# Small attention: parity-masked keys and 32-row score tiles in place of one masked key copy for each head, with extra matmuls in front of groups

## The chip, the core and the metric

The kernel runs on one core of a Trainium2 chip. A core has five engines with a program each: TensorE (PE in the profile, its weight loads apart as PEld), VectorE (DVE), ScalarE (ACT), GpSimd (POOL) and SyncE (SP, here only for transfers). They meet by semaphores. The metric is the device time of one execution in microseconds, lower is better; the kernel is given as the median of several runs.

## The reference

Four layers of a transformer-like model on x of shape (4, 256, 256), each an attention-like part and a feed-forward part. The change touches one routine that serves two of them, a causal attention with 16 heads of 16 features (the queries and keys of the first also turned by position), over sequences of 256 tokens:

```python
# q, k, v: (sequence, 256 tokens, 16 heads, 16 features)
scores = einsum("bqhd,bkhd->bhqk", q, k) * 16 ** -0.5
scores = where(causal, scores, -inf)
out = einsum("bhqk,bkhd->bqhd", softmax(scores), v)
x = x + out @ wo          # with a gate in the last layer
```

## The kernel before

Everything stays in the core's memory; `build` runs the layers one after the other. Tokens are worked in two halves of 512 (two sequences of 256). `small_attention(layer, h)` is called four times: for layer 0 and layer 3, each for half 0 and half 1. Each call is a phase of its own with a barrier at its end, in which every engine has its own block of code, and these blocks are the order of the work; only semaphores tie them together.

Float32 products are made of three matmuls in a faster format: an operand is split into a rounded high part and the rest (QKH and QKL for queries and keys, KMH and KML for masked keys), and `mm3` adds high by high (L80), high by low (L81) and low by high (L82).

A phase first normalises and transposes its input, computes queries and keys feature by feature (two tiles of 128 features each, eight heads to a tile; ORDER has the key tiles first), and the values V. Then comes a loop over NG = 16 groups. A group n is one sequence j (n // 8) and one pair of heads hp (n % 8): 256 queries by 256 keys for two heads, cut into query tile 1 (128 queries by 256 keys) and query tile 0 (128 queries by 128 keys, since the rest is masked).

A head fills only 16 of the 128 rows of a feature tile. So that a matmul over all 128 rows gives one head's scores, the keys are copied with all other heads' rows at zero: 16 heads for each of two sequences, 32 copies of 256 columns in each of KMH (by GpSimd, L730) and KML (by ScalarE, L848). The copies of the second sequence overwrite those of the first, when the scores that read them are done.

TensorE's order in the loop is written by hand: with `scores(0)` and `scores(1)` issued ahead, step n is: wait for the exponentials of group n (`ex`) and for the last copy out of the transposed tile (`pts`, n-1); six transposes of E (L815); `scores(n+2)`; `values(n-1)`. `scores` has three matmuls of 512 columns (both heads by 256 keys) and a mask matmul of 256 columns in bfloat16 (L787), then the same with 256 columns for query tile 0. `values` has six products of 17 columns (L802; each shows as two matmuls in the trace). VectorE does `shift(n+1)`: two maxima (L922, L923) and two subtractions (L927, L930) from the score banks into E, then `outputs(n-2)`: a reciprocal (L938) and a scaling (L940). ScalarE does `exps(n+1)` (L864), copies group n's transposed tile out (L875), then the masked copies for group n+4.

`warm(pe, n)` (L203) issues n matmuls of 512 columns on constants, whose result nobody reads; before the change they stand only where TensorE would wait at the start of a phase.

## Time and profile before

| | us |
|---|---|
| median of 3 runs | 1455.02 |
| lowest, highest | 1439.54, 1466.43 |
| the profiled execution | 1439.96 |
| its span in the trace | 1438.2 |
| mean granted clock of TensorE | 0.886 |

The profile is of one execution. "Busy" on PE counts the time that matmuls are in flight; since they are pipelined, a record's duration is longer than its distance to the next start, and it is distances between starts that add up to time. PEld are the loads of the stationary operand, which overlap the matmuls. The granted clock is 1.00 at 2.4 GHz and 0.50 at 1.2 GHz. "idle before <-releaser" says how long an engine waited before a group of instructions and what ended the wait. A form such as 128*64 after MATMUL is rows by columns of the array that the instruction uses.

### The profile page before, as it was taken

To read this page: it belongs to the slowest core of one execution; us is meant where nothing else is said; L and a number is where in the kernel's file an instruction comes from. 1 tells how busy PE (TensorE), PEld (TensorE's weight loads), DVE (VectorE), ACT (ScalarE), POOL (GpSimd) and SP (SyncE) were. 2 spreads that over 40 slices of the span, in tenths; PEclk is the share of its full clock that TensorE was granted. 3 is DMA by queue.
4 is the path that set the end of the run, shared out by engine and by line. 5 is a ranking of instruction groups with operands and counts; after the bars stand their busy time and mean duration, and the time that the engine had idled before them with its cause. 6 is when DMAs were issued, how large, how long until landed. Compare 5 with 4: busy or idle time off the path is not lost. (4 is left out here: it accounts for less than half of the span.)

```text
span 1438.2 us, 19822 instructions
## 1 busy us (share of the span) xinstructions
PE 1167.0 (81%) x7196; PEld 987.9 (69%) x7196; DVE 820.2 (57%) x2036; ACT 622.0 (43%) x1159; POOL 225.7 (16%) x252
## 2 busy tenths in 40 slices
PE   6959859869989899989699799725297998979888
PEld 3647647647957778878599689624175786858777
DVE  2366867667547465444476476455554655654544
ACT  3345846735526444434244144211063645623433
POOL 0000000004023032433000000000032403023332
PEclk9979968879979889989899999956599999979999
DMA  9200000000000022322000000000031000012222
GB/s 364 76 1 1 1 0 1 1 1 1 1 0 1 9 93 79 103 77 78 1 1 1 1 1 1 5 0 4 0 111 37 1 1 1 2 65 77 90 83 75
DMA packets 19280, 52.05 MB, mean 36 GB/s; under 512 B 3440, under 2 KB 5744, under 8 KB 19056
## 3 DMA queue, kind: packets, MB, share of 16 engines
q1 hardware_dynamic: 19184, 50.79, 10.9%
q8 instruction: 58, 0.95, 0.3%
q14 instruction: 38, 0.31, 0.1%
HBM read 49.73 MB, written 1.05 MB: 35 GB/s over the span
## 5 line engine op out<-in xcount | busy, mean ns | idle before, releaser
L1028 POOL TENSOR_TENSOR p_WML<-p_raw,p_WMH 128x768 fp32r<-128x768 f32 (+1 forms) x78 | 135.4, 1738 | 256.3 <-ACT p_WMH L1130 250.6
L203 PE MATMUL PS<-onesb,identb 128*128 128x512 bf16 x276 | 88.6, 465 | 50.6 <-PEq L163 36.8
L1188 ACT ACTIVATE p_AHI<-p_A 128x512 fp32r<-128x512 f32 x78 | 49.1, 629 | 177.4 <-DVE p_A L1329 177.3
L189 POOL TENSOR_SCALAR rstds<-mvs 128x4 f32<-128x4 f32 x16 | 3.7, 230 | 726.5 <-DVE mvs L184 249.7
L1329 DVE TENSOR_TENSOR p_A<-p_A,PS 128x512 f32<-128x512 f32 x62 | 42.6, 688 | 108.6 <-PE PS L1084 108.3
L1333 DVE TENSOR_TENSOR p_ALO<-p_A,p_AHI 128x512 fp32r<-128x512 f32 x78 | 61.9, 793 | 67.3 <-ACT p_AHI L1188 65.2
L80 PE MATMUL PS<-p_WMH,p_AHI 128*128 128x256 f32 x312 | 89.8, 288 | 12.8 <-DVE XS L1299 9.4
L802 PEld LDWEIGHTS PS<-p_V,p_PTS 128*128 128x128 f32 x768 | 94.8, 199 | 0.0
L802 PE MATMUL PS<-p_V,p_PTS 128*128 128x17 f32 x768 | 93.7, 262 | 0.0
L81 PE MATMUL PS<-p_WML,p_AHI 128*128 128x256 f32 x312 | 88.9, 285 | 0.0
L82 PE MATMUL PS<-p_WMH,p_ALO 128*128 128x256 f32 x312 | 88.8, 285 | 0.0
L203 PEld LDWEIGHTS PS<-onesb,identb 128*128 128x128 bf16 x276 | 29.0, 116 | 87.0 <-issue 55.9
L864 ACT ACTIVATE p_E<-p_E 128x768 f32<-128x768 f32 x64 | 54.1, 845 | 69.2 <-DVE p_E L930 69.2
L1130 ACT ACTIVATE p_WMH<-p_raw 128x896 fp32r<-128x896 f32 (+1 forms) x78 | 70.2, 901 | 26.0 <-PE PS L82 20.0
L730 POOL TENSOR_SCALAR p_KMH<-p_QKH,CP 128x256 fp32r<-128x256 f32 x128 | 63.6, 516 | 96.6 <-PE PS L787 51.6
L922 DVE TENSOR_REDUCE p_mx<-PS 128x2 f32<-128x512 f32 x64 | 44.2, 691 | 54.9 <-PE PS L787 54.9
L80 PEld LDWEIGHTS PS<-p_WMH,p_AHI 128*128 128x128 f32 x312 | 60.7, 195 | 18.5 <-issue 10.6
L80 PE MATMUL PS<-HH,p_WMH 128*128 128x512 f32 x140 | 61.8, 442 | 10.5 <-POOL p_WML L1028 4.8
L491 PEld LDWEIGHTS PS<-p_FT,p_PTS 128*128 128x128 f32 x512 | 64.9, 206 | 0.0
L491 PE MATMUL PS<-p_FT,p_PTS 128*128 128x33 f32 x512 | 64.2, 284 | 0.0
L815 PE MATMUL PS<-CP,p_E 128*128 128x128 f32 x384 | 54.7, 279 | 10.3 <-ACT p_E L864 6.4
L81 PEld LDWEIGHTS PS<-p_WML,p_AHI 128*128 128x128 f32 x312 | 60.6, 194 | 3.5
(353 smaller groups left out, 3329.7 us busy)
## 6 DMA issues: line engine op xcount, KB each, us to landing
p_raw<-in_moe SPq DMA_DIRECT2D x62, 448.0 KB, 3.2
p_fr<-in_fold SPq DMA_DIRECT2D x16, 512.0 KB, 7.9
p_raw<-in_ffn SPq DMA_DIRECT2D x16, 320.0 KB, 2.9
p_raw<-in_wpack SPq DMA_DIRECT2D x8, 416.0 KB, 8.4
CP<-in_consts SPq DMA_DIRECT2D x1, 1720.0 KB, 12.4
XS<-in_x SPq DMA_DIRECT2D x1, 1024.0 KB, 15.2
out<-XS SPq DMA_DIRECT2D x8, 128.0 KB, 2.5
p_ctr<-in_ctxT SPq DMA_DIRECT2D x1, 512.0 KB, 15.8
```

The lines of the kernel that those rows point to most:

```text
L80: pe.matmul(out, left[0], right[0], start=first, stop=False, skip_group_check=skip)
L81: pe.matmul(out, left[0], right[1], start=False, stop=False, skip_group_check=skip)
L82: return pe.matmul(out, left[1], right[0], start=False, stop=last, skip_group_check=skip)
L203: pe.matmul(PS[:, bank, :], identb[:, :], onesb[:, :].unsqueeze(1).broadcast_to([P, 4, P]), start=True, stop=True)
L491: m = pe.matmul(PS[:, 6 + n % 2, hh * 33:hh * 33 + 33], PTS[:, n % 2, hh // 2, hh % 2, mt, :], FT[:, 2 * (t // 2) + mt, 4 * hg + hh, :], s ...
L730: g.tensor_scalar(KMH[:, hd, :], QKH[:, 2 + hd // 8, j * S:(j + 1) * S].bitcast(F32), mask[:, hd % 8:hd % 8 + 1], 1.0, ALU.mult, ALU.mult) ...
L802: m = pe.matmul(PS[:, 6 + n % 2, at:at + HD + 1], PTS[:, n % 2, hh, c * P:c * P + P], V[:, 2 * j + kt, 2 * hp + hh, :], start=(kt == 0), s ...
L815: m = pe.transpose(PS[:, 4 + hh, c * P:c * P + P], E[:, n % 2, at:at + P], ident)
L864: act.activation(E[:, n % 2, :], E[:, n % 2, :], ACT.Exp, scale=scale).then_inc(s["ex"], 1)
L1028: g.tensor_tensor(WML[:, n % RING, :], raw[:, n % RAW, 0:SEL], WMH[:, n % RING, 0:SEL].bitcast(F32), ALU.subtract).then_inc(s["w_lo"], 1)
L1130: act.activation(WMH[:, n % RING, :], raw[:, n % RAW, :], ACT.Copy).then_inc(s["w_hi"], 1)
L1333: v.tensor_tensor(ALO[:, n % 3, :], A[:, b, :], AHI[:, n % 3, :].bitcast(F32), ALU.subtract).then_inc(s["a_lo"], 1)
```

## The change

The keys are masked by parity instead of by head. A block of 32 rows of a feature tile holds two heads, an even and an odd one. KMH and KML now hold each key tile twice, once with the odd heads' rows at zero and once with the even ones', over both sequences: four copies of 512 columns each on GpSimd and on ScalarE, all made before the loop, and no copies in the loop.

`scores` then takes 32 rows at a time: a matmul reads rows r to r+31 of the queries and of one parity copy, which gives one head. The two heads of a group now lie in neighbouring blocks of 32 rows (`heads_of`), and each has its own bank: 256 columns for query tile 1, then 128 columns for query tile 0. That makes twelve matmuls, alternating between the two blocks, and then four mask matmuls of 128 columns over all 128 rows. E, the maxima and the outputs follow the new layout with the same number of elements.

Two kinds of `warm` matmuls are added: twelve in front of the transposes of group 0 and again of group 1, and one in front of the value products of every group.

```diff
@@ -72,6 +72,8 @@
     "split": 8,
     "weights": 4,
     "elu": 4,
+    "fill": 12,
+    "group": 1,
 }
 
 
@@ -699,8 +701,8 @@
                 HX = XN
                 QKH = ph.sb("QKH", [P, 4, TOK], F32R)
                 QKL = ph.sb("QKL", [P, 4, TOK], F32R)
-                KMH = ph.sb("KMH", [P, NH, S], F32R)
-                KML = ph.sb("KML", [P, NH, S], F32R)
+                KMH = ph.sb("KMH", [P, 2, 2, TOK], F32R)
+                KML = ph.sb("KML", [P, 2, 2, TOK], F32R)
...
@@ -711,7 +713,11 @@
                 RB = PTS[:, :, :, :].rearrange("p a b c -> p (a b c)")[:, 0:2 * TOK].rearrange("p (a b) -> p a b", a=2)
                 NG = 2 * NH // 2
                 scale = HD ** -0.5
-                mask = const("headmask")
+                mask = const("parity")
+
+                def heads_of(hp):
+
+                    return 8 * (hp // 4) + 4 * (hp % 4 // 2) + hp % 2
                 wo = "o0" if own else "o3"
 
                 ORDER = (2, 3, 0, 1)
@@ -721,14 +727,11 @@
                     def _(g):
                         if own:
                             rms_gpsimd(g, s, h)
-                        g.wait_ge(s["qk_hi"], 2)
-                        for n in range(NG):
-                            j, hp = divmod(n, NH // 2)
-                            if j:
-                                g.wait_ge(s["sc"], hp + 1)
-                            for hd in (2 * hp, 2 * hp + 1):
-                                g.tensor_scalar(KMH[:, hd, :], QKH[:, 2 + hd // 8, j * S:(j + 1) * S].bitcast(F32),
-                                                mask[:, hd % 8:hd % 8 + 1], 1.0, ALU.mult, ALU.mult).then_inc(s["km_hi"], 1)
+                        for c in range(KC):
+                            g.wait_ge(s["qk_hi"], c + 1)
+                            for e in range(2):
+                                g.tensor_scalar(KMH[:, c, e, :], QKH[:, 2 + c, :].bitcast(F32),
+                                                mask[:, e:e + 1], 1.0, ALU.mult, ALU.mult).then_inc(s["km_hi"], 1)
                         if own:
                             rms_gpsimd(g, s, h, "rms2_sq", "rms2_eps", "rms2_rstd")
                         else:
@@ -774,18 +777,24 @@
 
                             j, hp = divmod(n, NH // 2)
                             b = 1 - n % 2
-                            pe.wait_ge(s["km_hi"], 2 * (n + 1))
-                            pe.wait_ge(s["km_lo"], 2 * (n + 1))
+                            c, e = hp // 4, hp % 2
+                            pe.wait_ge(s["km_hi"], 2 * (c + 1))
+                            pe.wait_ge(s["km_lo"], 2 * (c + 1))
                             if n >= 2:
                                 pe.wait_ge(s["sub"], 2 * (n - 1))
                             for qt in (1, 0):
                                 nk = P * (qt + 1)
                                 q0 = j * S + qt * P
-                                o = PS[:, 2 * b + 1 - qt, 0:2 * nk].rearrange("p (h k) -> p h k", h=2)
-                                mm3(pe, o, pair(QKH, QKL, slice(None), hp // 4, slice(q0, q0 + P)),
-                                    pair(KMH, KML, slice(None), slice(2 * hp, 2 * hp + 2), slice(0, nk)), True, False, skip=True)
-                                m = pe.matmul(o[:, :, nk - P:nk], identb[:, :], causalb[:, :].unsqueeze(1).broadcast_to([P, 2, P]),
-                                              start=False, stop=True, skip_group_check=True)
+                                at = slice(0, S) if qt else slice(S, S + P)
+                                for left, right, first in ((QKH, KMH, True), (QKH, KML, False), (QKL, KMH, False)):
+                                    for hh in range(2):
+                                        r = 32 * (2 * (hp % 4 // 2) + hh)
+                                        pe.matmul(PS[:, 2 * b + hh, at], left[r:r + 32, c, q0:q0 + P], right[r:r + 32, c, e, j * S:j * S + nk],
+                                                  start=first and qt == 1, stop=False, skip_group_check=True)
+                            for hh in range(2):
+                                for lo in (P, S):
+                                    m = pe.matmul(PS[:, 2 * b + hh, lo:lo + P], identb[:, :], causalb[:, :],
+                                                  start=False, stop=True, skip_group_check=True)
                             m.then_inc(s["sc"], 1)
 
                         def values(n):
@@ -794,24 +803,28 @@
                             pe.wait_ge(s["pts"], n + 1)
                             if n >= 2:
                                 pe.wait_ge(s["o_c"], n - 1)
+                            warm(pe, WARM["group"], bank=6 + n % 2)
                             for hh in range(2):
                                 for qt in range(2):
                                     at = (2 * qt + hh) * (HD + 1)
                                     for kt in range(qt + 1):
                                         c = kt if qt else 2
                                         m = pe.matmul(PS[:, 6 + n % 2, at:at + HD + 1], PTS[:, n % 2, hh, c * P:c * P + P],
-                                                      V[:, 2 * j + kt, 2 * hp + hh, :], start=(kt == 0), stop=(kt == qt))
+                                                      V[:, 2 * j + kt, heads_of(hp) + 2 * hh, :], start=(kt == 0), stop=(kt == qt))
                             m.then_inc(s["pv"], 1)
 
                         scores(0)
                         pe.wait_ge(s["v_c"], TT)
                         scores(1)
                         for n in range(NG):
+                            if n < 2:
+                                warm(pe, WARM["fill"])
                             pe.wait_ge(s["ex"], n + 1)
                             if n >= 1:
                                 pe.wait_ge(s["pts"], n)
                             for hh in range(2):
-                                for c, at in enumerate((hh * S, hh * S + P, 512 + hh * P)):
+                                for c in range(3):
+                                    at = 384 * hh + c * P
                                     m = pe.transpose(PS[:, 4 + hh, c * P:c * P + P], E[:, n % 2, at:at + P], ident)
                             m.then_inc(s["pt"], 1)
                             if n + 2 < NG:
@@ -838,20 +851,16 @@
                             split_scalar(act, s["tr_hi"], s["tr_done"], scale=const("ln1"))
                         else:
                             split_scalar(act, s["tr_hi"], s["tr_done"])
-                        def masks(n):
-
-                            j, hp = divmod(n, NH // 2)
-                            act.wait_ge(s["qk_lo"], 2)
-                            if j:
-                                act.wait_ge(s["sc"], hp + 1)
-                            for hd in (2 * hp, 2 * hp + 1):
-                                act.activation(KML[:, hd, :], QKL[:, 2 + hd // 8, j * S:(j + 1) * S].bitcast(F32), ACT.Copy,
-                                               scale=mask[:, hd % 8:hd % 8 + 1]).then_inc(s["km_lo"], 1)
+                        def masks(c):
+
+                            act.wait_ge(s["qk_lo"], c + 1)
+                            for e in range(2):
+                                act.activation(KML[:, c, e, :], QKL[:, 2 + c, :].bitcast(F32), ACT.Copy,
+                                               scale=mask[:, e:e + 1]).then_inc(s["km_lo"], 1)
 
                         for p, i in enumerate(ORDER):
-                            if p == 3:
-                                masks(0)
-                                masks(1)
+                            if p >= 2:
+                                masks(p - 2)
                             if own:
                                 act.wait_ge(s["q_sum"], p + 1)
                                 act.activation(QKH[:, i, :], RA[:, p % 2, :], ACT.Copy).then_inc(s["qk_hi"], 1)
@@ -863,8 +872,6 @@
                             act.wait_ge(s["sub"], 2 * (n + 1))
                             act.activation(E[:, n % 2, :], E[:, n % 2, :], ACT.Exp, scale=scale).then_inc(s["ex"], 1)
 
-                        masks(2)
-                        masks(3)
                         exps(0)
                         for n in range(NG):
                             if n + 1 < NG:
@@ -873,8 +880,6 @@
                             if n >= 2:
                                 act.wait_ge(s["pv"], n - 1)
                             act.activation(PTS[:, n % 2], PS[:, 4:6, 0:384], ACT.Copy).then_inc(s["pts"], 1)
-                            if n + 4 < NG:
-                                masks(n + 4)
                         split_scalar(act, s["hi2"], s["tr2"])
                         if own:
                             rms_scalar(act, s, h, XN, s["res"], RA[:, 0, 0:C], "rms2_sq")
@@ -917,17 +922,18 @@
 
...
-                            q1 = PS[:, 2 * (1 - b), :].rearrange("p (h k) -> p h k", h=2)
-                            q0 = PS[:, 2 * (1 - b) + 1, 0:256].rearrange("p (h k) -> p h k", h=2)
+                            q1 = PS[:, 2 * (1 - b):2 * (1 - b) + 2, 0:S]
+                            q0 = PS[:, 2 * (1 - b):2 * (1 - b) + 2, S:S + P]
+                            e = E[:, b, :].rearrange("p (h k) -> p h k", h=2)
                             v.tensor_reduce(mx[:, b, 0:2], q1, AX.X, ALU.max).then_inc(s["mxd"], 1)
                             v.tensor_reduce(mx[:, b, 2:4], q0, AX.X, ALU.max).then_inc(s["mxd"], 1)
                             if n >= 2:
                                 v.wait_ge(s["pt"], n - 1)
                             v.wait_ge(s["mxd"], 2 * n + 1)
-                            v.tensor_tensor(E[:, b, 0:512].rearrange("p (h k) -> p h k", h=2), q1,
+                            v.tensor_tensor(e[:, :, 0:S], q1,
                                             mx[:, b, 0:2].unsqueeze(2).broadcast_to([P, 2, S]), ALU.subtract).then_inc(s["sub"], 1)
                             v.wait_ge(s["mxd"], 2 * n + 2)
-                            v.tensor_tensor(E[:, b, 512:768].rearrange("p (h k) -> p h k", h=2), q0,
+                            v.tensor_tensor(e[:, :, S:S + P], q0,
                                             mx[:, b, 2:4].unsqueeze(2).broadcast_to([P, 2, P]), ALU.subtract).then_inc(s["sub"], 1)
 
                         def outputs(n):
@@ -937,7 +943,7 @@
                             o = PS[:, 6 + b, 0:4 * (HD + 1)].rearrange("p (a d) -> p a d", a=4)
                             v.reciprocal(rin[:, b, :], o[:, :, HD]).then_inc(s["rec"], 1)
                             v.wait_ge(s["rec"], n + 1)
-                            v.tensor_tensor(CTX[:, 2 * j:2 * j + 2, 2 * hp:2 * hp + 2, :],
+                            v.tensor_tensor(CTX[:, 2 * j:2 * j + 2, heads_of(hp):heads_of(hp) + 3:2, :],
                                             o[:, :, 0:HD].rearrange("p (q h) d -> p q h d", q=2),
                                             rin[:, b, :].rearrange("p (q h) -> p q h", q=2).unsqueeze(3).broadcast_to([P, 2, 2, HD]),
                                             ALU.mult).then_inc(s["o_c"], 1)
...
```

TensorE in the middle of the loop of the first phase, one step: before the change, from the transposes of group 3 (E into PS) over the scores of group 5 (QKH/QKL by KMH/KML, then the mask from causalb and identb) to the values of group 2 (V by PTS).

```order
L815 MATMUL PS<-CP,p_E 128x128 x6
L80 MATMUL PS<-p_KMH,p_QKH 128x512
L81 MATMUL PS<-p_KML,p_QKH 128x512
L82 MATMUL PS<-p_KMH,p_QKL 128x512
L787 MATMUL PS<-causalb,identb 128x2x128
L80 MATMUL PS<-p_KMH,p_QKH 128x256
L81 MATMUL PS<-p_KML,p_QKH 128x256
L82 MATMUL PS<-p_KMH,p_QKL 128x256
L787 MATMUL PS<-causalb,identb 128x256
L802 MATMUL PS<-p_V,p_PTS 128x17 x6
```

The same step of the changed kernel, whose lines are numbered 2 to 13 higher:

```order
L828 MATMUL PS<-CP,p_E 128x128 x6
L792 MATMUL PS<-p_KMH,p_QKH 128x256 x2
L792 MATMUL PS<-p_KML,p_QKH 128x256 x2
L792 MATMUL PS<-p_KMH,p_QKL 128x256 x2
L792 MATMUL PS<-p_KMH,p_QKH 128x128 x2
L792 MATMUL PS<-p_KML,p_QKH 128x128 x2
L792 MATMUL PS<-p_KMH,p_QKL 128x128 x2
L796 MATMUL PS<-causalb,identb 128x128 x4
L205 MATMUL PS<-onesb,identb 128x512
L812 MATMUL PS<-p_V,p_PTS 128x17 x6
```

Six matmuls over 128 rows became twelve over 32 rows (each row here stands for the two of a pair), two masks became four at the end of the batch, and one matmul on constants stands ahead of the values.

TensorE at the start of the loop, before the change, from the last mask matmul of group 1 to the end of the scores of group 2 and the next transposes:

```order
L787 MATMUL PS<-causalb,identb 128x256
L815 MATMUL PS<-CP,p_E 128x128 x6
L80 MATMUL PS<-p_KMH,p_QKH 128x512
L81 MATMUL PS<-p_KML,p_QKH 128x512
L82 MATMUL PS<-p_KMH,p_QKL 128x512
L787 MATMUL PS<-causalb,identb 128x2x128
L80 MATMUL PS<-p_KMH,p_QKH 128x256
L81 MATMUL PS<-p_KML,p_QKH 128x256
L82 MATMUL PS<-p_KMH,p_QKL 128x256
L787 MATMUL PS<-causalb,identb 128x256
L815 MATMUL PS<-CP,p_E 128x128 x6
```

And in the changed kernel:

```order
L796 MATMUL PS<-causalb,identb 128x128 x4
L205 MATMUL PS<-onesb,identb 128x512 x12
L828 MATMUL PS<-CP,p_E 128x128 x6
L792 MATMUL PS<-p_KMH,p_QKH 128x256 x2
L792 MATMUL PS<-p_KML,p_QKH 128x256 x2
L792 MATMUL PS<-p_KMH,p_QKL 128x256 x2
L792 MATMUL PS<-p_KMH,p_QKH 128x128 x2
L792 MATMUL PS<-p_KML,p_QKH 128x128 x2
L792 MATMUL PS<-p_KMH,p_QKL 128x128 x2
L796 MATMUL PS<-causalb,identb 128x128 x4
L205 MATMUL PS<-onesb,identb 128x512 x12
L828 MATMUL PS<-CP,p_E 128x128 x6
```

Twelve matmuls of 512 columns now stand ahead of the first and of the second set of transposes; they wait for nothing.

ScalarE in the first phase, with its waits: the last rows ahead of the loop and its first two steps, before the change (L848 are masked copies, L857 the last high part, L864 the exponentials, L875 the copy out).

```order
L848 ACTIVATE p_KML<-p_QKL,CP 128x256 [waits p4_qk_lo]
L848 ACTIVATE p_KML<-p_QKL,CP 128x256
L848 ACTIVATE p_KML<-p_QKL,CP 128x256 [waits p4_qk_lo]
L848 ACTIVATE p_KML<-p_QKL,CP 128x256
L864 ACTIVATE p_E<-p_E 128x768 [waits p4_sub] x2
L875 ACTIVATE p_PTS<-PS 128x768 [waits p4_pt]
L848 ACTIVATE p_KML<-p_QKL,CP 128x256 [waits p4_qk_lo]
L848 ACTIVATE p_KML<-p_QKL,CP 128x256
L864 ACTIVATE p_E<-p_E 128x768 [waits p4_sub]
L875 ACTIVATE p_PTS<-PS 128x768 [waits p4_pt]
```

And in the changed kernel:

```order
L866 ACTIVATE p_QKH<-p_E 128x512 [waits p4_q_sum]
L858 ACTIVATE p_KML<-p_QKL,CP 128x512 [waits p4_qk_lo]
L858 ACTIVATE p_KML<-p_QKL,CP 128x512
L866 ACTIVATE p_QKH<-p_E 128x512 [waits p4_q_sum]
L873 ACTIVATE p_E<-p_E 128x768 [waits p4_sub] x2
L882 ACTIVATE p_PTS<-PS 128x768 [waits p4_pt]
L873 ACTIVATE p_E<-p_E 128x768 [waits p4_sub]
L882 ACTIVATE p_PTS<-PS 128x768 [waits p4_pt]
```

The copies have left the loop; the last of them stand ahead of the last high part.

## Rows read from the trace of the kernel before

**Rows 1.** Page, costliest groups: VectorE's first maximum of a group, over all phases.

```profile
L922 DVE TENSOR_REDUCE p_mx<-PS 128x2 f32<-128x512 f32 x64 | 44.2, 691 | 54.9 <-PE PS L787 54.9
```

**Rows 2.** Busy time by stage: window, length, engines (count), PEclk, DMA share, GB/s.

```profile
339.00:386.00 47.00, 44.94 (x353) 39.13 (x352) 33.05 (x85) 31.78 (x53) 8.86 (x20) 1.00 0.01 1
...
1205.00:1252.00 47.00, 44.94 (x355) 39.20 (x353) 33.19 (x85) 31.96 (x53) 8.64 (x19) 1.00 0.01 1
390.00:403.70 13.70, 11.06 (x52) 10.58 (x51) 2.95 (x8) 2.51 (x6) 0.00 (x0) 0.50 0.01 1
```

**Rows 3.** Instructions in order of time, PE, one step: start, us, what, idle before.

```profile
369.44 1.41 PE L802 MATMUL PS<-p_V,p_PTS 128*128 128x17 f32 x12
370.70 0.85 PE L815 MATMUL PS<-CP,p_E 128*128 128x128 f32 x6
371.31 0.48 PE L80 MATMUL PS<-p_KMH,p_QKH 128*128 128x512 f32 x1
371.62 0.39 PE L81 MATMUL PS<-p_KML,p_QKH 128*128 128x512 f32 x1
...
372.34 0.28 PE L81 MATMUL PS<-p_KML,p_QKH 128*128 128x256 f32 x1
...
372.57 0.28 PE L787 MATMUL PS<-causalb,identb 128*128 128x256 bf16 x1
372.69 0.52 PE L802 MATMUL PS<-p_V,p_PTS 128*128 128x17 f32 x4
```

**Rows 4.** The same view, VectorE and ScalarE behind these scores, then PE again.

```profile
372.89 0.69 DVE L922 TENSOR_REDUCE p_mx<-PS 128x2 f32<-128x512 f32 x1 [0.95 <-PE PS L787]
...
374.43 0.42 DVE L930 TENSOR_TENSOR p_E<-PS,p_mx 128x256 f32<-128x256 f32 x1
374.88 0.84 ACT L864 ACTIVATE p_E<-p_E 128x768 f32<-128x768 f32 x1 [0.92 <-DVE p_E L930]
375.63 0.79 ACT L875 ACTIVATE p_PTS<-PS 128x768 f32<-128x768 f32 x1
377.21 0.63 PE L815 MATMUL PS<-CP,p_E 128*128 128x128 f32 x4
```

**Rows 5.** The same view, PE at the start of the first loop.

```profile
337.54 0.50 PE L80 MATMUL PS<-p_KMH,p_QKH 128*128 128x512 f32 x1 [1.32 <-DVE p_QKL L897]
...
340.15 0.28 PE L787 MATMUL PS<-causalb,identb 128*128 128x256 bf16 x1
342.02 0.87 PE L815 MATMUL PS<-CP,p_E 128*128 128x128 f32 x6 [1.59 <-ACT p_E L864]
...
343.92 0.28 PE L787 MATMUL PS<-causalb,identb 128*128 128x256 bf16 x1
344.67 0.52 PE L815 MATMUL PS<-CP,p_E 128*128 128x128 f32 x3 [0.47 <-ACT p_PTS L875]
```

**Rows 6.** The same view, PE: warm matmuls ahead of the first phase's products.

```profile
319.54 1.89 PE L203 MATMUL PS<-onesb,identb 128*128 128x512 bf16 x8
```

**Rows 7.** The same view, PE and PEld in the set-up, where forms of 64 rows or columns occur.

```profile
50.78 1.11 PE L342 MATMUL PS<-p_m2s,p_fr 128*128 128x64 f32 x4
51.83 0.69 PE L344 MATMUL PS<-p_fr 128*64 128x256 f32 x1
51.83 0.69 PE L324 MATMUL PS<-p_fr 128*64 128x128 f32 x2
...
52.87 0.69 PE L325 MATMUL PS<-p_fr 64*64 64x128 f32 x2
...
51.83 0.18 PEld L344 LDWEIGHTS PS<-p_fr 128*64 128x64 f32 x1
51.83 0.18 PEld L324 LDWEIGHTS PS<-p_fr 128*64 128x64 f32 x1
```

**Rows 8.** The same view, PE: the last two groups' values in the second and first phase.

```profile
485.52 2.75 PE L802 MATMUL PS<-p_V,p_PTS 128*128 128x17 f32 x24
...
390.45 5.14 PE L802 MATMUL PS<-p_V,p_PTS 128*128 128x17 f32 x24
```

More of the change, by code:

```diff
@@ L45 @@
 CCOLS = [
-    ("ident", P), ("causal", P), ("headmask", 8), ("halfmask", 2), ("tri", P),
+    ("ident", P), ("causal", P), ("parity", 2), ("halfmask", 2), ("tri", P),
     ("ropec", S), ("ropes", S), ("kvc", 2 * DC), ("kvs", 2 * DC), ("lower", NE * NE), ("upper", NE * NE),
@@ L1926, in _layout @@
         "ident": np.eye(P), "causal": np.where(feat[None, :] > feat[:, None], MASKED, 0.0),
-        "headmask": (feat[:, None] // 16 == np.arange(8)[None, :]),
+        "parity": (feat[:, None] // 16 % 2 == np.arange(2)[None, :]),
         "halfmask": (feat[:, None] // 64 == np.arange(2)[None, :]),
```

## The prediction

> **What bounds the kernel now.** I first looked at where VectorE waits, since it reads every score tile. Over the four phases its first maximum of a group waited 54.9 us, nearly all for the mask matmul that closes a score batch [rows 1]. So the loops wait for TensorE. Busy time by stage agrees: in 47.0 us of a loop PE is busy 44.9, VectorE 33 and ScalarE 32, at full granted clock, in the fourth phase as in the first [rows 2]. The timeline of one step shows why: PE never rests. Values take from 369.44 to 370.70, 1.26 us; transposes to 371.31, 0.61; the scores to 372.69, 1.38. The sum is 3.25, and two steps later the transposes start at 377.21, 6.51 after 370.70, so a step is 3.25 us [rows 3, 4]. Behind the scores lies a chain through VectorE and ScalarE that must be back within two steps. It ends with the copy out at 375.63 + 0.79 = 376.42, and the transposes that need it begin at 377.21 [rows 4]. It has 0.79 us to spare in 6.51, so even a very fast PE could bring a step to about (6.51 - 0.79) / 2 = 2.86 us and no lower. I therefore cost the change on PE's program, 64 steps in all (16 groups, four phases), at the profiled execution's 1439.96 us.
>
> **The scores.** First the pieces of the old batch. Two matmuls of 256 columns at the end take from 372.34 to 372.57, 0.115 us each; the closing mask, 256 columns, takes 0.12 until the values start. Two masks are 0.24, so the six products are 1.38 - 0.24 = 1.14 us [rows 3].
>
> The new batch has twelve products over 32 rows. What matters is whether the two of a pair, which lie in different rows of the array and write different banks, run side by side. No row of this trace has a 32-row tile. The nearest is the set-up: L344 and L324 use two different halves of the array's columns, and both their loads and both their matmuls begin at 51.83 [rows 7]. Two tiles can thus load and run at once, and going from one tile to another of the same form cost no gap there. I take this for row blocks too. A pair then costs one matmul: 0.12 for 256 columns. For 128 columns the load is the floor: the value products have only 17 columns and still come 1.26 / 12 = 0.105 apart [rows 3]. Six pairs: 3 x 0.12 + 3 x 0.11 = 0.69 us. Bounds: from 0.54 (3 x 0.12 + 3 x 0.06, if a load of 32 rows were short and only columns counted) to 1.38 (no overlap: 6 x 0.12 + 6 x 0.11).
>
> The Trainium skill ("TensorE: Matmul & The Clock Gate", Part 3) says that matmuls in distinct row groups run concurrently, each further one starting about 4 ns later. By that rule the six pairs would be 0.69 + 6 x 0.004 = 0.71 us, an estimate from that page; no run here shows a 32-row tile yet, only the column halves, which agree.
>
> The masks become four of 128 columns: 4 x 0.06 = 0.24, as before, taking half of the 0.12 for half the columns. Bound above: 0.105 each, if loads set the pace, 0.18 more.
>
> **The switches of form.** This speaks against the change. In the set-up the four L342 (128 rows, 128 columns of the array) last 1.11 us with a record of about 0.42, so they start 0.23 apart and the last at 51.47. The next form starts at 51.83, 0.36 later: 0.13 late. The first matmul of a new form then holds its successor back: the two L325 are 0.69 - 0.42 = 0.27 apart, 0.04 more than 0.23 [rows 7]. A switch costs 0.17. That was at half clock, as the pace of 0.21 to 0.23 a load shows: the values of two groups, 24 matmuls, took 5.14 us at half clock and 2.75 at full [rows 8]. At full clock the tail to be emptied is the record of 512 columns less their streaming, 0.39 - 2 x 0.115 = 0.16, against 0.42 - 0.21 = 0.21 at half, so little shorter; I keep 0.17. A group now has two switches, into 32 rows after the transposes and out before the masks: 0.34 us. Bounds: 0, and 0.4.
>
> The Trainium skill ("TensorEngine Tiling (Array Packing)", Key Properties) states that changing the tiling mode drains the engine while changing only the tile does not. The set-up rows agree on both. Had every change of row block been a switch, twelve in a group, the loop would cost 10 x 0.17 x 64 = 109 us more.
>
> **The matmul ahead of the values.** Eight such took 1.89 us; with a record of 0.39, that of a 512-column matmul [rows 3], they start (1.89 - 0.39) / 7 = 0.214 apart [rows 6]. It stands in PE's order with nothing to hide it: 0.21 in every group.
>
> A new step is 0.61 + 1.26 + 0.21 + 0.69 + 0.24 + 0.34 = 3.35 us, 0.10 more than 3.25 and still above the chain's 2.86. Over 64 groups: **+6.4 us**.
>
> **The twelve in front of two groups.** 12 x 0.214 = 2.57 us each. In the first loop PE ended the scores of group 1 at 340.15 + 0.12 = 340.27 and waited for the exponentials until 342.02. Twelve matmuls reach to 342.84: 0.82 beyond the cover. The scores of group 2 ended at 343.92 + 0.12 = 344.04, and PE waited until 344.67, 0.63 us; there the twelve stick out by 1.94 [rows 5]. Since the loop is PE's from there on, nothing takes this back: 2.76 a phase, **+11.0 us** over four. Queued behind these matmuls are the transposes, and ScalarE's copy out and VectorE wait for those.
>
> **The copies.** GpSimd's and ScalarE's copies leave the loop. In it ScalarE waited 0.92 us for VectorE in each group anyway and had time for them [rows 4]; the gain is zero. The loop's first score matmul waited for the split queries from VectorE, not for a copy [rows 5], and 8 copies of 256 columns on ScalarE become 4 of 512 there. A pair now stands ahead of the third high part; at 0.84 for 768 columns [rows 4] it takes at most 2 x 0.84 = 1.7 us, and VectorE's split of that part comes later by no more. I take 0. VectorE's and the exponentials' sizes do not change: 0.
>
> **Sum.** 6.4 + 11.0 = 17.4 us: the profiled execution would go from 1439.96 to 1457.4. The median of the runs shown is 15 us above that execution; with the same addition it gives 1455.0 + 17.4 = **1472 us**.
>
> **Rivals.**
> *The pairs do not overlap* (one load at a time). The six pairs cost 1.38, not 0.69: 0.69 x 64 = 44 us more, 1516 us. For it: every full-width load in the trace keeps its distance of 0.105. Against it: the two halves that load together [rows 7]. 0.15.
>
> *The clock falls in the loops.* In the loops it was granted fully, and it fell to 0.50 behind the first when the matmuls thinned out [rows 2]. A 32-row matmul uses a quarter of the array, and the switches leave gaps. A group at half clock costs about 3.3 more (the values alone 5.14 / 2 = 2.57 instead of 1.26 [rows 8]). With a quarter of the groups cold: 16 x 3.3 = 53, 1525 us; four cold groups are enough to reach 2%. Against it: PE stays as full as before, and the added matmuls are long. 0.09.
>
> *Faster: the chain becomes the bound.* If a switch at full clock is free and a short load suffices, PE's step is 0.61 + 1.26 + 0.21 + 0.54 + 0.24 = 2.86, the chain's floor. That saves 0.39 x 64 = 25, less 11 for the twelves: 14 us, 1441 us. The turning point is a gain of 11 / 64 = 0.17 a group, a step of 3.08: the two switches together must cost under 0.07. For it: no switch at full clock is in the trace. 0.16. The Trainium skill (first page named, LDWEIGHTS) says that a load goes by columns, not rows, so that a 32-row load is no shorter; that speaks against half of this rival.
>
> **How the numbers follow.** My forecast, pairs overlap and switches cost as in the set-up, has 0.60, with its own range 1457 to 1483. 2% is 29 us, about what a measurement of this kernel can tell from no change. Slower by more: the first two rivals, 0.24, and the upper end of my own case (switches at 0.2, masks at the load's pace, 0.09), 0.33. Faster by more would need the fast rival and more, for example the clock holding through the tails of two phases, where it fell in one and not in another (2.4 us each [rows 8]): 0.06. Same: 0.61. The range goes from the middle of the fast rival, 1446, to the first slow one, 1517.
>
> **What would show it.** In the changed profile a step of the loop should be 3.35 us, counted from transposes to transposes. Pairs right: the two matmuls of a pair start within some 10 ns; wrong: 0.11 apart. Switches right: about 0.17 between the last transpose and the first 32-row matmul, and before the first mask, beyond their usual distance. The twelves right: PE waits for nothing in front of the first two sets of transposes, and the second set starts about 4.5 us after the first, where it was 344.67 - 342.02 = 2.65 [rows 5]. I am wrong above all if the granted clock in a loop is below 1.00, or if VectorE's first maximum no longer waits for PE.

## The result

The changed kernel is 1.2% slower: 1459.8 us (median of 20 runs) against 1443.0 for the kernel before (20 runs), a ratio of 1.0119 with a 95% interval of 1.0094 to 1.0145. On 1443 that is 17.2 us, between 13.6 and 20.9. The forecast was 17.4 us more and a time within 2%. The absolute 1472 was set on the 1455 of the first three runs of the kernel before; over twenty that kernel has 1443.0, 12 us lower, and the changed one lies 12 us under the 1472. Every ratio here is to the kernel before as timed in the same session (its median was 1443 to 1458 us from session to session), and it leaves out, of each kernel, the executions more than 1.5% above its fastest.

The profiled execution of the changed kernel has a span of 1471.6 us. Of the 33.4 us over the span before, 16.0 had passed before the first of the four loops began (the first maximum of group 0 is at 355.15, before the change at 339.14), where TensorE's clock differs from run to run: up to there it was at half for 136.5 us, before the change for 92.2. Two later runs whose code is the same up to that point (eight and none, eight and six, below) began their first loops at 354.92 and 340.13. So I compare the loops themselves, from VectorE's first maximum of group 0 to that of group 15: 46.77 us in each before, and 51.66, 51.74, 50.05 and 50.04 now. The sum is 16.4 us more, close to the 17.2 of the timed runs.

The page, VectorE's first maximum and the added matmuls (columns as in [rows 1]):

```profile
L205 PE MATMUL PS<-onesb,identb 128*128 128x512 bf16 x436 | 145.6, 462 | 48.9 <-PEq L165 37.0
...
L928 DVE TENSOR_REDUCE p_mx<-PS 128x2 f32<-128x512 f32 x64 | 44.2, 691 | 70.0 <-PE PS L796 70.0
```

The maximum still waits for the mask matmul that closes a batch, and 15 us longer than in [rows 1]: TensorE is still the bound. The 160 more matmuls on constants (436 against 276) are the 96 in front of the first two groups and the 64 single ones.

Instructions in order of time, PE, one step of the first loop, which answers to [rows 3]:

```profile
380.22 1.41 PE L812 MATMUL PS<-p_V,p_PTS 128*128 128x17 f32 x12
381.47 0.85 PE L828 MATMUL PS<-CP,p_E 128*128 128x128 f32 x6
382.26 0.38 PE L792 MATMUL PS<-p_KMH,p_QKH 32*128 32x256 f32 x2
382.48 0.28 PE L792 MATMUL PS<-p_KML,p_QKH 32*128 32x256 f32 x2
382.60 0.28 PE L792 MATMUL PS<-p_KMH,p_QKL 32*128 32x256 f32 x2
382.71 0.22 PE L792 MATMUL PS<-p_KMH,p_QKH 32*128 32x128 f32 x2
382.77 0.28 PE L792 MATMUL PS<-p_KML,p_QKH 32*128 32x128 f32 x2
382.88 0.28 PE L792 MATMUL PS<-p_KMH,p_QKL 32*128 32x128 f32 x2
383.09 0.40 PE L796 MATMUL PS<-causalb,identb 128*128 128x128 bf16 x4
383.32 0.38 PE L205 MATMUL PS<-onesb,identb 128*128 128x512 bf16 x1
383.54 0.63 PE L812 MATMUL PS<-p_V,p_PTS 128*128 128x17 f32 x5
```

Each row of L792 is a pair, and two matmuls together last 0.38 or 0.28 us, as long as one alone: they run side by side (in the trace the second starts 3 to 8 ns after the first). From values to values the step is 383.54 - 380.22 = 3.32 us. It splits into values 1.25, transposes and the first switch 0.79, the twelve 32-row matmuls and the second switch 0.83, masks 0.23, the single matmul 0.22.

Granted clock and busy time in a loop, for three of them (columns as in [rows 2]), and the three microseconds ahead of the first of them:

```profile
359.10:410.00 50.90, 50.90 (x513) 45.07 (x512) 31.41 (x82) 22.92 (x30) 0.00 (x0) 1.00 0.01 2
461.50:516.00 54.50, 54.38 (x544) 48.72 (x542) 32.23 (x86) 23.33 (x30) 0.00 (x0) 1.00 0.01 1
1155.00:1206.00 51.00, 51.00 (x515) 45.13 (x513) 32.93 (x86) 23.50 (x31) 0.00 (x0) 1.00 0.01 1
...
355.70:359.10 3.40, 3.40 (x20) 1.85 (x17) 3.26 (x8) 0.95 (x2) 0.00 (x0) 0.51 0.02 5
```

ScalarE does 9 us less in a loop and GpSimd nothing, and neither makes a step shorter. The last row is new: at the start of the first loop the clock fell for 3.4 us. It fell at 355.6, within the score batch of group 1, before the twelve in front of group 0 had begun, and it was back before they ended (PE in order of time):

```profile
356.76 3.88 PE L205 MATMUL PS<-onesb,identb 128*128 128x512 bf16 x12
```

At full clock twelve of them last 2.75 us.

VectorE's first maxima at the start of the first and of the third loop:

```profile
355.15 0.69 DVE L928 TENSOR_REDUCE p_mx<-PS 128x2 f32<-128x512 f32 x1
...
362.49 0.69 DVE L928 TENSOR_REDUCE p_mx<-PS 128x2 f32<-128x512 f32 x1 [3.54 <-PE PS L796]
...
366.90 0.69 DVE L928 TENSOR_REDUCE p_mx<-PS 128x2 f32<-128x512 f32 x1 [2.46 <-PE PS L796]
...
1152.72 0.69 DVE L928 TENSOR_REDUCE p_mx<-PS 128x2 f32<-128x512 f32 x1
...
1162.87 0.69 DVE L928 TENSOR_REDUCE p_mx<-PS 128x2 f32<-128x512 f32 x1 [2.46 <-PE PS L796]
```

From group 0's maximum to group 3's it took 7.72 us before in every loop, and takes 10.15 in the third and 11.75 in the first. The 1.6 us between these two are what the 3.4 us at half clock cost. Over the twelve steps from there to group 15 a loop loses 12 x 0.07 = 0.85. So of the 16.4 us, 2 x 2.43 + 2 x 4.05 = 13.0 come from the starts of the four loops, and 3.4 from the steps. Of the 13.0, 3.2 are the half clock at the start of the first two loops.

### The profile page after: what moved, and what is told of

It reads as the page before. It is cut to its first block and busy times, and to the rows that moved or that the text cites. A ratio compares the mean times of both kernels' runs of the same rounds, so it can differ in the third digit from the quotient of the medians.

```text
span 1471.6 us, 20910 instructions
## 1 busy us (share of the span) xinstructions
PE 1212.6 (82%) x7868; PEld 1025.1 (70%) x7868; DVE 820.3 (56%) x2036; ACT 580.8 (39%) x1047; POOL 172.8 (12%) x140
## 5 line engine op out<-in xcount | busy, mean ns | idle before, releaser
L205 PE MATMUL PS<-onesb,identb 128*128 128x512 bf16 x436 | 145.6, 462 | 48.9 <-PEq L165 37.0
L205 PEld LDWEIGHTS PS<-onesb,identb 128*128 128x128 bf16 x436 | 47.7, 117 | 100.7 <-issue 67.1
L812 PEld LDWEIGHTS PS<-p_V,p_PTS 128*128 128x128 f32 x768 | 98.2, 196 | 1.9
L493 PEld LDWEIGHTS PS<-p_FT,p_PTS 128*128 128x128 f32 x512 | 76.2, 236 | 0.0
L493 PE MATMUL PS<-p_FT,p_PTS 128*128 128x33 f32 x512 | 75.3, 310 | 0.0
L530 PE MATMUL PS<-CP,p_PR 128*128 128x128 f32 x256 | 48.8, 355 | 19.2 <-ACT p_PR L592 19.2
L530 PEld LDWEIGHTS PS<-CP,p_PR 128*128 128x128 f32 x256 | 42.9, 188 | 29.4 <-issue 27.1
```

What stands on the lines that cost most here:

```text
L205: pe.matmul(PS[:, bank, :], identb[:, :], onesb[:, :].unsqueeze(1).broadcast_to([P, 4, P]), start=True, stop=True)
L493: m = pe.matmul(PS[:, 6 + n % 2, hh * 33:hh * 33 + 33], PTS[:, n % 2, hh // 2, hh % 2, mt, :], FT[:, 2 * (t // 2) + mt, 4 * hg + hh, :], s ...
L530: m = pe.transpose(PS[:, 4 + hh // 2, (hh % 2) * 256 + mt * P:(hh % 2) * 256 + mt * P + P], PR[:, n % 2, hh, mt * P:mt * P + P], ident)
L812: m = pe.matmul(PS[:, 6 + n % 2, at:at + HD + 1], PTS[:, n % 2, hh, c * P:c * P + P], V[:, 2 * j + kt, heads_of(hp) + 2 * hh, :], start=(k ...
```

## Experiments

The theory was that TensorE's program adds up, matmul by matmul, at full clock. The rivals doubted the overlap of the pairs, the price of a switch, and above all that the added matmuls are only work: they might be what keeps the clock.

### Without the twelve

```diff
-    "fill": 12,
+    "fill": 0,
```

> The changed kernel without the twelve matmuls in front of groups 0 and 1; the one in every group stays. Theory (TensorE's program adds up): a step stays 3.32 us, and 2.76 us go from the start of each loop, 11 us in all, so about 6 us over the kernel before (ratio 1.004), and TensorE waits about 1.7 us ahead of the first transposes again. Rival (the twelve keep the clock): without them the granted clock falls in the first groups of a loop, a group costs up to 3.3 us more there, and the time is no lower than the changed kernel's 1.012.

Measured: 1620.5 us, ratio 1.120 (1.113 to 1.128). The rival holds and the theory falls. In all four loops the clock fell within 4 us of the start and stayed at half to the end:

```profile
347.00:430.00 83.00, 83.00 (x477) 75.50 (x476) 32.58 (x82) 23.66 (x29) 0.00 (x0) 0.50 0.00 1
483.00:566.00 83.00, 83.00 (x477) 75.50 (x476) 32.44 (x82) 23.75 (x29) 0.00 (x0) 0.50 0.00 1
1217.00:1300.00 83.00, 83.00 (x477) 75.49 (x478) 33.03 (x82) 23.46 (x29) 0.00 (x0) 0.50 0.00 1
1342.00:1425.00 83.00, 83.00 (x477) 75.50 (x476) 32.82 (x82) 23.40 (x29) 0.00 (x0) 0.50 0.00 1
```

PE shows as busy all the time, and the clock does not come back: 83 us of unbroken matmuls at 0.50. A step takes 6.17 us instead of 3.32. The rival had expected a few cold groups at the start; it is the whole loop.

### Without the single ones, and without both kinds

```diff
-    "group": 1,
+    "group": 0,
```

> The changed kernel without the one matmul in front of each group's values; the twelves stay. Theory: 0.21 us go from each of 64 steps, which become 3.11 us, 14 us in all, so about 3 us over the kernel before (ratio 1.002), at full granted clock in the loops. Rival (it keeps the clock): the granted clock falls to 0.50 within the loops, steps of over 6 us appear, and the time is above the changed kernel's 1.012 ratio.

Measured: 1465.4 us, ratio 1.0106 (1.005 to 1.016), which can't be told from the changed kernel's 1.0119. In the trace the loops hold full clock (two of them after 3.4 us at half, as above) and a step is 3.16 us, 0.16 shorter, not 0.21. The step shows where the rest went (PE in order of time):

```profile
376.80 0.27 PE L792 MATMUL PS<-p_KMH,p_QKL 32*128 32x128 f32 x2
377.00 0.40 PE L796 MATMUL PS<-causalb,identb 128*128 128x128 bf16 x4
377.24 1.46 PE L812 MATMUL PS<-p_V,p_PTS 128*128 128x17 f32 x12
378.55 0.63 PE L828 MATMUL PS<-CP,p_E 128*128 128x128 f32 x4
```

The values now take 1.31 us, 0.06 more. With the single matmul ahead, the second value matmul starts 0.03 us after the first, without it 0.08: the single matmul had covered a load. The four loops add up to 195.8 us against 203.5, so the trace has 8 us of gain; the timed runs, with an interval of 8 us to either side, neither show nor exclude it. For a loop in steady state the single matmul is not needed.

```diff
-    "fill": 12,
-    "group": 1,
+    "fill": 0,
+    "group": 0,
```

> The row tiles and parity masks alone, none of the added matmuls on constants. Theory: step 3.11 us, no time in front of the first groups: 25 us under the changed kernel, 8 us under the kernel before (ratio 0.994). Rival (the clock needs them): granted clock below 1.00 in the loops and a ratio of 1.01 or more. A second rival: each of the two kinds alone is enough for the clock, so that both single removals gain and this one loses.

Measured with neither kind: 1608.2 us, ratio 1.109 (1.103 to 1.115), all loops at half clock, a step 5.85 us:

```profile
405.30 2.68 PE L812 MATMUL PS<-p_V,p_PTS 128*128 128x17 f32 x12
407.82 1.52 PE L828 MATMUL PS<-CP,p_E 128*128 128x128 f32 x6
409.27 0.58 PE L792 MATMUL PS<-p_KMH,p_QKH 32*128 32x256 f32 x2
...
410.74 0.61 PE L796 MATMUL PS<-causalb,identb 128*128 128x128 bf16 x4
411.14 1.19 PE L812 MATMUL PS<-p_V,p_PTS 128*128 128x17 f32 x5
```

Values 2.52, transposes 1.45, the 32-row batch 1.47, masks 0.40: each part nearly twice its length. So the change without any added matmuls loses 11%, and the twelve turn that into 1%.

### The kernel before with the added matmuls

Against the kernel before, the single matmul ahead of the values and the twelve in groups 0 and 1, nothing else:

```diff
+                            warm(pe, WARM["group"], bank=6 + n % 2)
...
+                            if n < 2:
+                                warm(pe, WARM["fill"])
```

> The kernel before with only the added matmuls: twelve in front of groups 0 and 1, one in front of every group's values. Theory: 11 us for the twelves and 0.21 x 64 = 14 us for the single ones, 25 us over the kernel before (ratio 1.017), step 3.47 us. Rival (they are partly hidden, or give clock back in the tails of the phases): under 1.010.

Measured: 1476.0 us, ratio 1.0177 (1.012 to 1.023), as the theory has it (1.017). A step is 3.47 us, and a loop 52.02 us against 46.77 in all four, at full clock: 21 us in the loops, where 25 had been forecast. In the old kernel these matmuls are pure cost. It is the changed kernel that needs the twelve.

### Row blocks in turn

The loop over the two blocks, `hh`, moves from the inside to the outside, so that six matmuls of one block come ahead of six of the other:

```diff
-                            for qt in (1, 0):
...
-                                for left, right, first in ((QKH, KMH, True), (QKH, KML, False), (QKL, KMH, False)):
-                                    for hh in range(2):
+                            for hh in range(2):
+                                for qt in (1, 0):
...
+                                    for left, right, first in ((QKH, KMH, True), (QKH, KML, False), (QKL, KMH, False)):
```

> The changed kernel with the same twelve 32-row matmuls of a group in another order: all six of the first head's row block, then all six of the second's, so that no two that could run side by side stand next to each other but one pair. Theory (the pairs' overlap is worth 0.69 us a group): the step goes from 3.32 to about 4.0 us, 0.69 x 64 = 44 us over the changed kernel, ratio about 1.042 to the kernel before. Rival (the engine works out the overlap whatever the order, or it is worth little): step and time as in the changed kernel, 1.012.

Measured: 1615.0 us, ratio 1.124 (1.114 to 1.134), far over both expectations, because the loops lost the clock after a few groups. While it was full, in a stretch of the third loop, a step was 3.67 us, 0.35 more instead of 0.69 (PE in order of time):

```profile
1224.79 0.38 PE L792 MATMUL PS<-p_KMH,p_QKH 32*128 32x256 f32 x1
1225.01 0.27 PE L792 MATMUL PS<-p_KML,p_QKH 32*128 32x256 f32 x1
1225.13 0.27 PE L792 MATMUL PS<-p_KMH,p_QKL 32*128 32x256 f32 x1
1225.14 0.38 PE L792 MATMUL PS<-p_KMH,p_QKH 32*128 32x256 f32 x2
1225.30 0.33 PE L792 MATMUL PS<-p_KML,p_QKH 32*128 32x128 f32 x2
1225.41 0.34 PE L792 MATMUL PS<-p_KMH,p_QKL 32*128 32x128 f32 x2
1225.59 0.21 PE L792 MATMUL PS<-p_KMH,p_QKH 32*128 32x128 f32 x1
1225.65 0.27 PE L792 MATMUL PS<-p_KML,p_QKH 32*128 32x128 f32 x1
1225.77 0.27 PE L792 MATMUL PS<-p_KMH,p_QKL 32*128 32x128 f32 x1
1225.97 0.40 PE L796 MATMUL PS<-causalb,identb 128*128 128x128 bf16 x4
```

The first block's first two matmuls run alone, and so do the last three of the second; those in between overlap. The second block's first one started at 1225.14 beside the first block's third, although three more of the first block stand before it in the program. So the engine won part of the overlap back, and the 0.35 us are what undoing about half of it cost. Half of 0.69 is 0.35, which agrees with the pairs' 0.69 us a group; the whole was not measured, since in no run did the twelve go one after the other.

### Masks between, and with more matmuls on constants

The masks of query tile 1 ahead of the 32-row matmuls of query tile 0, so that a group has four switches:

```diff
-                            for hh in range(2):
-                                for lo in (P, S):
+                                for hh in range(2):
+                                    lo = P if qt else S
```

> The changed kernel with the two masks of query tile 1 moved ahead of the 32-row matmuls of query tile 0: the same matmuls, but four switches of form in a group instead of two. Theory (a switch costs 0.17 us): step 3.66 us, 22 us over the changed kernel, ratio 1.027. Rival (a switch at full clock is nearly free and the 0.18 and 0.10 us seen are something else): step 3.32 to 3.40, ratio 1.012 to 1.016.

Measured: 1602.9 us, ratio 1.113 (1.095 to 1.132). At full clock a step is 3.63 us, 0.31 more for two more switches: 0.155 each, against 0.17 expected. At half clock a step is 6.59 us against 6.17 of the run without the twelve, 0.21 for each switch. But here too the clock fell within the loops, after 9 to 10 groups at full clock in the first two and after fewer in the others (windows of the first loop, ahead of the fall and behind it):

```profile
350.00:384.00 34.00, 34.00 (x317) 27.97 (x316) 19.24 (x49) 13.26 (x17) 0.00 (x0) 1.00 0.01 1
384.00:417.00 33.00, 33.00 (x178) 28.22 (x177) 12.53 (x34) 9.01 (x11) 0.00 (x0) 0.50 0.00 1
```

In the next run two matmuls on constants stand in each group instead of one:

```diff
-    "group": 1,
+    "group": 2,
```

> The kernel with four switches of form in a group, whose loops lost the clock midway (step 3.63, then 6.59 us, 1603 us), with two matmuls on constants in every group instead of one; twelve and twelve in front as there. Theory (the loop loses the clock because too little streams in a step, so more useless work holds it): full clock in all loops, step 3.63 + 0.21 = 3.84 us, about (3.84 - 3.25) x 64 + 12 = 50 us over the kernel before, ratio 1.034. Rival (the switches themselves cost the clock, whatever streams): half clock in the loops again, ratio 1.11 or more.

Measured: 1603.5 us, ratio 1.098 (1.088 to 1.107). One loop of four ran through at full clock with a step of 3.84; the others fell to 0.50 and 7.00 us a step. More useless matmuls do not hold the clock of that order of work. The theory behind this run, that more useless work in a step holds the clock, is not borne out; nor is its rival in full, since one loop did hold and the ratio is under 1.11.

### Which of the twelve matter

A count for each of the two groups in place of one number, and no single ones. The first of four kernels has 8 and 0, the others 8 and 3, 8 and 6, 0 and 12.

```diff
-    "fill": 12,
-    "group": 1,
+    "fill": (8, 0),
+    "group": 0,
...
-                                warm(pe, WARM["fill"])
+                                warm(pe, WARM["fill"][n])
```

> The row tiles with eight matmuls on constants in front of group 0 only (1.7 us, as long as the wait there), none in front of group 1, none in every group. The run without any fell to half clock at the start of each loop and stayed there to its end (step 5.85 us), the one with twelve and twelve held full clock (step 3.16). Theory (a loop keeps the clock with which it starts, and covering the wait ahead of group 0 is enough): full clock, step 3.16 us, 3 to 5 us under the kernel before, ratio 0.997. Rival (group 1's twelve are what brings the clock back): at least one loop at half clock, and then 33 us more for each such loop, ratio 1.02 to 1.11.

> As the run with eight in front of group 0, with three more in front of group 1, about as long as the 0.6 us that TensorE waits there. Theory: the same, ratio 0.997, and more surely at full clock. Rival: as there, 33 us for each loop that falls to half clock.

> The row tiles with eight and six matmuls on constants in front of groups 0 and 1, none in every group; with eight and three, the time lay at 1436 to 1494 us over twelve runs, at full clock in the profiled one. Theory (six in front of group 1 make sure of the clock): all runs within 1436 to 1465 us, step 3.16, 0.6 us a loop more than with three, ratio 1.00. Rival (the clock is lost in some runs as before): runs 32 us and more above the rest.

> The row tiles with twelve matmuls on constants in front of group 1 only, none in front of group 0 and none in every group. Theory (a dense stretch brings the clock back after it fell in the wait ahead of group 0): the first groups may run at half clock, the loops then run at full clock, step 3.16 us, 1.9 to 4 us a loop for the twelve, ratio about 1.005. Rival (the wait ahead of group 0 must be covered, the clock once lost stays lost): loops at half clock, step 5.85, 33 us each, up to ratio 1.09.

| in front of group 0, group 1 | median us (runs) | lowest to highest | loops in the trace |
|---|---|---|---|
| 8, 0 | 1488.4 (6) | 1451 to 1587 | three at full clock, one at half |
| 8, 3 | 1454.2 (12) | 1436 to 1494 | four at full clock, two of them after 3.4 us at half |
| 8, 6 | 1461.6 (12) | 1444 to 1471 | four at full clock, two of them after 3.4 us at half |
| 0, 12 | 1472.1 (4) | 1457 to 1475 | four at full clock from group 1 on |

With eight and none, the clock of the third loop fell at its start, came back as the eight ended, fell again 7 us later and stayed at half; the loop took 77.2 us where the other three took 45.6, so one lost loop is 31.6 us. That fits times spread over 135 us, though only one execution has a trace. With none and twelve, the clock fell in every loop, in the first at 347.9, and came back during the twelve in front of group 1:

```profile
347.90:349.20 1.30, 1.30 (x14) 0.92 (x10) 1.30 (x4) 0.00 (x0) 0.00 (x0) 0.50 0.00 0
349.20:350.27 1.07, 0.00 (x2) 0.01 (x1) 1.07 (x4) 0.84 (x1) 0.00 (x0) 0.50 0.00 0
...
348.00:358.00 10.00, 8.93 (x45) 5.30 (x44) 5.14 (x12) 3.23 (x4) 0.00 (x0) 0.50 0.01 2
358.00:401.00 43.00, 43.00 (x459) 39.64 (x457) 29.43 (x78) 19.90 (x26) 0.00 (x0) 1.00 0.01 2
```

The first two rows settle an order: the clock was at half while TensorE still worked on the score batch of group 1, 1.3 us before its wait ahead of group 0 began (1.07 us, to 350.27). So here, as in the first loop of the changed kernel, that wait is not what brought the clock down, and matmuls in front of group 0 come too late to prevent such a fall. In the traces of the twelve kernels with row tiles, the changed one among them, the clock fell within 4 us of VectorE's first maximum in 33 of 48 loops; in the two with the old score batch, in none of 8.

So it is the dense stretch that brings the clock back, and a cover of the first wait alone is not safe. Eight and six is the cheapest that kept all its runs together: ratio 1.0062 (1.001 to 1.011). Eight and three has 1.0048 (0.999 to 1.011), with two runs of twelve some 30 us and more above the others; twelve in front of group 1 alone has 1.0143 (1.006 to 1.022). Neither of the first two is shown to beat the kernel before, and they are hardly shown to lose: their medians over all runs are 1461.6 and 1454.2, where the kernel before had 1453.2 and 1458.1 beside them, and their four loops add up to 187.3 and 185.2 us against its 187.1.

### Masks first

The four masks ahead of the twelve 32-row products, with eight and six in front and no single ones. The masks now open the accumulation and the last product closes it.

```diff
+                            for hh in range(2):
+                                for lo in (P, S):
+                                    pe.matmul(PS[:, 2 * b + hh, lo:lo + P], identb[:, :], causalb[:, :],
+                                              start=(lo == P), stop=False, skip_group_check=True)
```

> The row tiles with the four masks ahead of the twelve 32-row products instead of behind them, eight and six matmuls on constants in front of groups 0 and 1, none in every group. There are still two switches of form in a group, but the second now stands ahead of the value products, whose first load cost 0.12 us there anyway. Theory: step 3.16 - 0.1 = 3.06 us, 9 us under the kernel before less 3 us for the matmuls in front, ratio 0.996. Rival 1 (both are paid in full): step 3.16, ratio 1.00. Rival 2 (the loop loses the clock): ratio 1.02 or more.

Measured: 1513.5 us, ratio 1.040 (1.033 to 1.047). Both rivals hold. PE in order of time, third loop, while it was at full clock:

```profile
1204.67 0.85 PE L828 MATMUL PS<-CP,p_E 128*128 128x128 f32 x6
1205.36 0.39 PE L787 MATMUL PS<-causalb,identb 128*128 128x128 bf16 x4
1205.68 0.38 PE L796 MATMUL PS<-p_KMH,p_QKH 32*128 32x256 f32 x2
...
1206.51 1.51 PE L812 MATMUL PS<-p_V,p_PTS 128*128 128x17 f32 x12
1207.87 0.85 PE L828 MATMUL PS<-CP,p_E 128*128 128x128 f32 x6
```

A step is 3.20 us, 0.04 more than with the masks behind, and the values take 1.36 instead of 1.31: the switch ahead of them is paid in full. All four loops lost the clock for good, between group 6 and group 11, with the very matmuls that held it in the other order.

## Why the prediction was right, point by point

**TensorE bounds the loops.** Right: the maximum waits for the closing mask in 70.0 us, and the copies that left ScalarE and GpSimd brought nothing: PE is busy in all of the 50.90 us of a loop's window, so no wait was left that they could have shortened.

**The pairs.** Right: they overlap, loads included, and the run with blocks in turn agrees with 0.69 by half of it. One 128-column pair takes 0.06 and not 0.11: the loads start 0.11 apart here too (382.60, 382.71, 382.82), but this pair had been held back by the 256 columns ahead of it, so the next follows sooner.

**The switches.** Right in size: 0.155 each where two were added, against 0.17. But I had taken the 0.17 from half clock and other forms [rows 7] and kept it, since a switch at full clock would be little shorter. At half clock these switches cost 0.21, so the clock does matter, and that 0.17 came so near to 0.155 is in part luck. The two are not alike either: in the step shown, the one into the 32-row tiles costs 0.20 (the first pair starts 0.20 after the last transpose instead of 0.11, and holds the next for 0.22 instead of 0.12), the one out of them 0.10.

**The single matmul.** 0.22 in PE's order, as forecast (0.21), but 0.16 net: without it a load of the values lies open, and that cover I had missed.

**The step.** 3.35 forecast, 3.32 measured, 0.07 over the 3.25 of before instead of 0.10.

**The twelve.** The arithmetic was right where the clock held: over the first three steps a loop loses 10.15 - 7.72 = 2.43 us, where 2.76 and three times 0.10 had been forecast, 3.06. In the first and second loop another 1.6 was lost at half clock, which the sum did not have; in the profile without the single ones this loss fell on the third and fourth loop instead. It is luck that the total fits so well: the starts cost 2.5 us less than forecast over four loops and the later steps 1.4 less, and 3.2 us of half clock, nowhere in the sum, made most of that good. So 17.4 stands against 16.4 in the traces and 17.2 in the timed runs; without that loss the traces would have 13.2.

**The reading that failed.** I priced the twelve as a loss with nothing behind it, "nothing takes this back". Taking them away moves the ratio from 1.012 to 1.120, some 155 us, 131 of them in the four loops. In the changed kernel the clock rival is the rule and not the exception: without them it comes true in all four loops. I had named the mechanism and its price, about 3.3 us a group (2.85 measured, 6.17 - 3.32), and gave it 0.09 on two grounds. That PE stays as full as before is none: its busy share read 100% in the loops at half clock. That the added matmuls are long was the better one, but I did not draw from it that they earn their price.

**The other rivals.** No overlap: excluded. Faster by free switches and short loads: excluded by the 0.155 and by a step of 3.16 even without the single matmul.

**What stays open.** What in the new score batch costs the clock was not settled. With a second stretch of matmuls in front of group 1, every loop of 3.16 or 3.32 us in the traces held full clock; loops of 3.20 (masks first), 3.63 and 3.67 did not, and of those of 3.84 one in four did, though the 3.20 has the same matmuls as the 3.16 and the 3.84 has more of them. The old kernel's loops held it at 3.25 and at 3.47. The change also made four mask matmuls out of two and moved the masked copies; no run has the one without the other, so that it is the 32-row tiles themselves is likely but not shown.

## What to carry to other kernels

Small-K products in neighbouring row blocks do overlap and come cheap, but each change between row tiles and the full array cost some 0.16 us here, which ate nearly all of the gain (a step of 3.16 us without the single matmul, against 3.25 before); collect them into few batches. Where such tiles replace full-array matmuls, read the granted clock in every loop and time several runs, because the same loop can then run at two speeds, here a factor 1.85 apart. And before dropping matmuls that look useless, run once without them: a sum at constant clock can't price them.

## What the runs showed that I had not expected

A loop without any wait on TensorE, 83 us long, stays at half clock to its end. The same loop entered at full clock can keep it: with eight and none in front, three of four did. Those three had the same wait of 0.6 us ahead of group 2 as the one that lost it.

Matmuls in different row blocks can start out of program order: in the run with blocks in turn one started at 1225.14, 0.1 us ahead of a matmul of the other block that stands three places before it.

A step at half clock is 1.85 times one at full clock (5.85 to 3.16), not twice.
